# A four-layer transformer on one core: shorter routing arithmetic, another order of norm passes behind the causal output, and transposes of both batches at once

### Which function is being tuned?

```python
def _route(xf, router_w, e_bias):
    S = xf.shape[0]
    scores = jax.nn.sigmoid(xf @ router_w.T)
    sb = scores + e_bias
    epg = E // G
    grp = jax.lax.top_k(sb.reshape(S, G, epg), K // TG)[0].sum(-1)
    gidx = jax.lax.top_k(grp, TG)[1]
    gmask = jnp.zeros((S, G), bool).at[jnp.arange(S)[:, None], gidx].set(True)
    emask = jnp.repeat(gmask, epg, axis=1)
    masked = jnp.where(emask, sb, -jnp.inf)
    topk_idx = jax.lax.top_k(masked, K)[1]
    w = jnp.take_along_axis(scores, topk_idx, axis=1)
    w = w / (w.sum(-1, keepdims=True) + 1e-20)
    return (topk_idx, w)
...
shared = jax.nn.silu(xf @ sh_gate_w) * (xf @ sh_up_w) @ sh_down_w
...
h = jax.nn.silu(g) * u
o = jax.lax.ragged_dot(h, down_w, group_sizes)
o = o * w.reshape(-1)[order][:, None]
routed = jnp.zeros_like(xf).at[tok].add(o)
return (shared + routed).reshape(Bq, Tq, Cq)
```

### What was edited?

In the causal output stage, the variance pass of chunk 0 and the centring pass of chunk 1 are issued in the middle of the last chunk's eight products, and the second variance pass moves ahead of the third centring pass. In the routing, the comparison of groups is a difference written to two PSUM banks and two merged operations on it; the kept groups are applied by one minimum with a limit per group (very large for kept, very negative for dropped); picking the chosen experts' scores is one merged operation. The last weighting writes two halves, each with the same 512 tokens of both batches side by side, so that 8 transposes of 128x128 do the work of 16 of 128x64. They stand ahead of the last of the 8 shared parts, and stores and first loads go by halves of each batch.

```diff
@@ -1084,14 +1084,22 @@
             pe.wait_ge(*ready(c))
             for i in range(parts):
                 last = pe.matmul(R.ps[:, c, :], w[:, i, :], rhs(i, c), start=(i == 0), stop=(i == parts - 1))
+                if parts > 2 and c == 3 and i == parts // 2:
+                    join.norm.variance(pe, 0)
+                    join.norm.centre(pe, 1)
             last.then_inc(proj, 1)
-            if c >= 2:
+            if c == 2 or c == 3 and parts <= 2:
                 join.norm.centre(pe, c - 2)
-            if c == 3:
+            if c == 3 and parts <= 2:
                 join.norm.variance(pe, 0)
-        join.norm.centre(pe, 2)
-        join.norm.variance(pe, 1)
-        join.norm.centre(pe, 3)
+        if parts <= 2:
+            join.norm.centre(pe, 2)
+            join.norm.variance(pe, 1)
+            join.norm.centre(pe, 3)
+        else:
+            join.norm.variance(pe, 1)
+            join.norm.centre(pe, 2)
+            join.norm.centre(pe, 3)
         join.norm.variance(pe, 2)
         if not join.last_later:
             join.norm.variance(pe, 3)
@@ -1716,7 +1724,7 @@
     sb = lambda n, s, d=F32: ctx.enter_context(nc.sbuf_tensor("ex_" + n, s, d))
     sem = lambda n: nc.alloc_semaphore("ex_" + n)
     w_dram = nc.dram_tensor("ex_w_dram", [E, N], F32, kind="Internal").ap()
-    wT = sb("wT", [E, N])
+    wT = sb("wT", [B * E, T])
     wb = sb("wb", [128, 2, N])
     rw, bias, before, shw = W.rw, W.bias, W.before, W.shw
     score = sb("score", [128, TB, E])
@@ -1724,9 +1732,10 @@
     hi, lo = sb("hi", [128, TB * GRP, 4]), sb("lo", [128, TB * GRP, 4])
     t1, t2 = sb("t1", [128, TB * GRP, 4]), sb("t2", [128, TB * GRP, 4])
     grp = sb("grp", [128, TB, GRP])
-    gt, eq = sb("gt", [128, TB, GRP * GRP]), sb("eq", [128, TB, GRP * GRP])
+    eq = sb("eq", [128, TB, GRP * GRP])
     rank = sb("rank", [128, TB, GRP])
-    keep, drop = sb("keep", [128, TB, GRP]), sb("drop", [128, TB, GRP])
+    limit = sb("limit", [128, TB, GRP])
+    paired = sb("paired", [128, TB // B, B, E])
     masked = sb("masked", [128, TB, E])
     left = sb("left", [128, TB, E])
     top = sb("top", [128, TB, 8])
@@ -1739,6 +1748,7 @@
     sh_g, sh_u, sh_silu, sh_copied, sh_hid, sh_down = (
         sem("sh_" + n) for n in ("g", "u", "silu", "copied", "hid", "down"))
     SH = 2 * NC
+    SH_FIRST = 7
 
     wg, wu, wd = W.wg, W.wu, W.wd
     s = sb("s", [C, 2, CW])
@@ -1766,15 +1776,16 @@
 
         load(0, 0)
         load(1, 1)
-        for b in range(B):
-            sp.wait_ge(out_a, b + 1)
-            sp.wait_ge(out_d, b + 1)
-            sp.dma_start(w_dram[:, b * T:(b + 1) * T], wT[:, b * T:(b + 1) * T]).then_inc(w_stored[b], 16)
-        for b in range(B):
-            sp.wait_ge(w_stored[b], 16)
+        by_half = lambda x: x.rearrange("p (b h t) -> p b h t", b=B, h=2)
+        for h in range(2):
+            sp.wait_ge(out_d if h else out_a, 1)
+            for b in range(B):
+                sp.dma_start(by_half(w_dram)[:, b, h, :], wT[b * E:(b + 1) * E, h * CW:(h + 1) * CW]).then_inc(w_stored[h], 16)
+        for h in range(2):
+            sp.wait_ge(w_stored[h], 32)
             for e in range(2):
-                sp.dma_start(wb[e * EH:(e + 1) * EH, 0, b * T:(b + 1) * T],
-                             w_dram[e:e + 1, b * T:(b + 1) * T].broadcast_to([EH, T])).then_inc(w_first[b], 16)
+                sp.dma_start(by_half(wb[e * EH:(e + 1) * EH, 0, :])[:, :, h, :],
+                             by_half(w_dram[e:e + 1, :])[:, :, h, :].broadcast_to([EH, B, CW])).then_inc(w_first[h], 16)
         load_routed(1, 1)
         with sp.Fori(1, STEPS) as kk:
             for slot in range(2):
@@ -1807,7 +1818,7 @@
             pe.matmul(R.ps[:, i % 4, :], shw[:, 2, i // 4, :], shh[:, i % 2, :], start=(i < 4), stop=True,
                       skip_group_check=True).then_inc(sh_down, 1)
 
-        for i in range(SH):
+        def shared(i):
             if i:
                 pe.wait_ge(sh_silu, i)
             pe.matmul(R.ps[:, G_BANK, :], shw[:, 0, i // 4, :], h_chunk(R, i % 4), start=True, stop=True)\
@@ -1818,16 +1829,20 @@
                 .then_inc(sh_u, 1)
             if i:
                 shared_down(i - 1)
+
+        for i in range(SH_FIRST):
+            shared(i)
+        for h in range(2):
+            pe.wait_ge(weighed, h + 1)
+            for i in range(4):
+                last = pe.transpose(R.ps[:, 6 + h, i * 128:(i + 1) * 128],
+                                    paired[:, 4 * h + i].rearrange("p b e -> p (b e)"), R.ident[:])
+            last.then_inc(turned, 1)
+        for i in range(SH_FIRST, SH):
+            shared(i)
         shared_down(SH - 1)
-
-
         pe.wait_ge(sh_silu, SH)
         pe.wait_ge(sh_copied, SH)
-        pe.wait_ge(weighed, 1)
-        for tb in range(TB):
-            last = pe.transpose(R.ps[0:E, 4 + tb // 4, (tb % 4) * 128:(tb % 4 + 1) * 128], score[:, tb, :], R.ident[:])
-            if tb % 4 == 3:
-                last.then_inc(turned, 1)
 
         def down(kk, i):
 
@@ -1856,8 +1871,8 @@
                 if not first:
                     down(kk if i >= 2 else kk - 1, i - 2 if i >= 2 else i + 6)
 
-        pe.wait_ge(out_a, 2)
-        pe.wait_ge(out_d, 2)
+        pe.wait_ge(out_a, 1)
+        pe.wait_ge(out_d, 1)
         step(0, True)
         with pe.Fori(1, STEPS) as kk:
             step(kk)
@@ -1874,15 +1889,15 @@
         logits = R.ps[:, 0:2, :].rearrange("p a (t e) -> p (a t) e", e=E)
         act.activation(score[:], logits, ACT.Sigmoid).then_inc(scored, 1)
         for i in range(SH):
+            if i == SH_FIRST:
+                act.wait_ge(turned, 1)
+                act.activation(wT[:, 0:CW], R.ps[:, 6, :], ACT.Copy).then_inc(out_a, 1)
             act.wait_ge(sh_g, i + 1)
             if i >= 2:
                 act.wait_ge(sh_hid, i - 1)
             act.activation(shs[:, i % 2, :], R.ps[:, G_BANK, :], ACT.Silu).then_inc(sh_silu, 1)
             act.wait_ge(sh_u, i + 1)
             act.activation(shu[:, i % 2, :], R.ps[:, U_BANK, :], ACT.Copy).then_inc(sh_copied, 1)
-        for g in (0, 2):
-            act.wait_ge(turned, g + 1)
-            act.activation(wT[:, g * CW:(g + 1) * CW], R.ps[0:E, 4 + g, :], ACT.Copy).then_inc(out_a, 1)
 
         def step(kk, first=False):
             for i in range(8):
@@ -1934,24 +1949,22 @@
 
         own = grp[:].unsqueeze(3).broadcast_to([128, TB, GRP, GRP])
         other = grp[:].unsqueeze(2).broadcast_to([128, TB, GRP, GRP])
-        g4 = lambda x: x[:].rearrange("p t (a b) -> p t a b", a=GRP)
-        tt(g4(gt), other, own, ALU.is_gt)
-        tt(g4(eq), other, own, ALU.is_equal)
+        g4 = lambda x: x.rearrange("p t (a b) -> p t a b", a=GRP)
+        gt = R.ps[:, 6:8, :].rearrange("p a (t g) -> p (a t) g", g=GRP * GRP)
+        tt(g4(gt), other, own, ALU.subtract)
         dve.wait_ge(routed, n)
-        tt(eq[:], eq[:], before[:].unsqueeze(1).broadcast_to([128, TB, GRP * GRP]), ALU.mult)
+        after(dve.scalar_tensor_tensor(eq[:], gt, 0.0, before[:].unsqueeze(1).broadcast_to([128, TB, GRP * GRP]),
+                                       ALU.is_equal, ALU.mult))
         dve.wait_ge(routed, n)
-        tt(gt[:], gt[:], eq[:], ALU.add)
+        after(dve.scalar_tensor_tensor(gt, gt, 0.0, eq[:], ALU.is_gt, ALU.add))
         dve.wait_ge(routed, n)
         after(dve.tensor_reduce(rank[:], g4(gt), X_AXIS, ALU.add))
         dve.wait_ge(routed, n)
-        ts(keep[:], rank[:], 3.5, None, ALU.is_lt)
+        ts(limit[:], rank[:], 3.5, -4e37, ALU.subtract, ALU.mult)
         dve.wait_ge(routed, n)
-        ts(drop[:], keep[:], 1e38, -1e38, ALU.mult, ALU.add)
         e4 = lambda x: x[:].rearrange("p t (g e) -> p t g e", g=GRP)
         wide = lambda x: x[:].unsqueeze(3).broadcast_to([128, TB, GRP, 8])
-        tt(e4(masked), e4(sbias), wide(keep), ALU.mult)
-        dve.wait_ge(routed, n)
-        tt(e4(masked), e4(masked), wide(drop), ALU.add)
+        tt(e4(masked), e4(sbias), wide(limit), ALU.min)
         dve.wait_ge(routed, n)
 
         for tb in range(TB):
@@ -1960,9 +1973,7 @@
             dve.wait_ge(top_step, tb + 1)
             dve.match_replace(left[:, tb, :], top[:, tb, :], masked[:, tb, :], -2e38).then_inc(top_step, 1)
         dve.wait_ge(top_step, 2 * TB)
-        tt(left[:], left[:], masked[:], ALU.is_lt)
-        dve.wait_ge(routed, n)
-        tt(score[:], score[:], left[:], ALU.mult)
+        after(dve.scalar_tensor_tensor(score[:], left[:], -2e38, score[:], ALU.is_equal, ALU.mult))
         dve.wait_ge(routed, n)
         after(dve.tensor_reduce(tot[:], score[:], X_AXIS, ALU.add))
         dve.wait_ge(routed, n)
@@ -1970,10 +1981,12 @@
         dve.wait_ge(routed, n)
         after(dve.reciprocal(tot[:], tot[:]))
         dve.wait_ge(routed, n)
-        dve.tensor_tensor(score[:], score[:], tot[:].unsqueeze(2).broadcast_to([128, TB, E]), ALU.mult).then_inc(weighed, 1)
-        for g in (1, 3):
-            dve.wait_ge(turned, g + 1)
```

(11 more changed lines are left out.)

### What does the profiler show before the change?

One profiled execution on the slowest core, in us unless ns is written; L12 is line 12 of the kernel. 1 busy time (PEld: TensorE's weight loads), 2 busy tenths in 40 slices (PEclk: granted clock), 3 DMA queues, 4 the chain that ended last, 5 costly groups with the idle time before them and its releaser, 6 DMA issues. The chain is left out here.

```text
span 2350.4 us, 42571 instructions
## 1 busy us (share of the span) xinstructions
PE 2157.9 (92%) x16848; PEld 991.9 (42%) x16848; DVE 1641.0 (70%) x2066; ACT 1363.4 (58%) x2669; POOL 186.0 (8%) x371
## 2 busy tenths in 40 slices
PE   5899999999999689999989999999999979999999
PEld 2232333233334223222336666666666534444444
DVE  6999999999954699999465555555555365555553
ACT  3689888888883378988744444444444332222243
POOL 3000000000002400000000000000000020000000
PEclk7899999999999789999999999999999989999999
DMA  4000000001000200010000000000000005455420
GB/s 142 13 13 6 13 15 12 6 13 31 2 1 0 84 26 24 10 45 2 2 4 1 5 5 5 1 5 20 1 1 2 1 20 128 115 122 127 118 70 18
DMA packets 48100, 72.08 MB, mean 31 GB/s; under 512 B 10597, under 2 KB 35045, under 8 KB 43952
## 3 DMA queue, kind: packets, MB, share of 16 engines
q1 hardware_dynamic: 45908, 67.98, 11.1%
q10 hardware_dynamic: 668, 1.04, 0.1%
q0 software_dynamic: 1344, 0.52, 0.1%
HBM read 61.70 MB, written 7.88 MB: 30 GB/s over the span
## 5 line engine op out<-in xcount | busy, mean ns | idle before, releaser
L908 ACT ACTIVATE a0p<-ps 128x512 f32<-128x512 f32 x1024 | 541.9, 599 | 112.3 <-PE ps L812 97.8
L918 DVE TENSOR_REDUCE a0nm<-ps 128x2 f32<-128x1024 f32 x512 | 587.4, 1212 | 11.4 <-PE ps L792 9.2
L826 PE MATMUL ps<-a0p,a0vst 128*32 128x256 f32 x4096 | 327.8, 392 | 25.9 <-ACT a0p L908 14.2
L908 ACT ACTIVATE a1p<-ps 128x512 f32<-128x512 f32 x512 | 274.8, 596 | 68.5 <-PE ps L812 60.1
L918 DVE TENSOR_REDUCE a1nm<-ps 128x2 f32<-128x1024 f32 x256 | 294.8, 1213 | 11.3 <-PE ps L792 10.5
L812 PE MATMUL ps<-a0qm,a0k 32*128 32x512 bf16 x1024 | 273.5, 386 | 0.1
L1664 DVE TENSOR_REDUCE canm<-ps 128x1 f32<-128x128 f32 (+7 forms) x256 | 182.0, 753 | 115.2 <-PE ps L1501 114.6
L792 PE MATMUL ps<-a0k,a0q 32*128 32x512 bf16 x1024 | 203.4, 396 | 28.2 <-DVE a0nm L918 21.8
L1893 ACT ACTIVATE ex_s<-ps 128x512 f32<-128x512 f32 x128 | 76.4, 597 | 253.9 <-PE ps L1848 253.9
L1608 ACT ACTIVATE cap_long<-ps,canm 128x1024 f32<-128x1024 f32 (+3 forms) x128 | 121.4, 952 | 174.7 <-DVE canm L1664 174.7
L792 PE MATMUL ps<-a1k,a1q 64*128 64x512 bf16 x512 | 150.1, 404 | 26.5 <-DMA a1k<-a1mask 14.5
(11 more groups left out here) (306 smaller groups left out, 2689.6 us busy)
## 6 DMA issues: line engine op xcount, KB each, us to landing
ex_wb<-ex_w_dram SPq DMA_DIRECT2D x62, 512.0 KB, 6.2
a0parts<-a0parts_sb SPq DMA_DIRECT2D x8, 384.0 KB, 3.6
a1parts<-a1parts_sb SPq DMA_DIRECT2D x8, 384.0 KB, 3.5
f2wg<-in_ex_gate SPq DMA_DIRECT2D x32, 64.0 KB, 1.8
f2wu<-in_ex_up SPq DMA_DIRECT2D x32, 64.0 KB, 1.9
f2wd<-in_ex_down SPq DMA_DIRECT2D x32, 64.0 KB, 1.9
mod_w<-in_L_wmod SPq DMA_DIRECT2D x4, 384.0 KB, 6.1
a0q<-a0parts SPq DMA_DIRECT2D x62, 24.0 KB
```

The lines of the kernel that those rows point to most:

```text
L826: last = pe.matmul(R.ps[32 * j:32 * j + 32, 6, cols], vst[:, g, s, j * HG // 4, :], p[:, s % 2, j, cols], start=(g == 0 and s == 0 and hal ...
L908: act.activation(p[:, s % 2, e, :], R.ps[:, score_bank(n), :], ACT.Exp).then_inc(exp_done, 1)
L918: dve.tensor_reduce(nm[:, u % 2, tb, 2 - 2 * z:4 - 2 * z, hf], R.ps[:, bank:bank + 2, :], X_AXIS, ALU.max, negate=True).then_inc(bank_free, 1)
```

### How long did it take before?

| | |
|---|---|
| median of 3 runs | 2354.3 us (2353.8 to 2354.41) |
| time of the profiled execution | 2352.25 us |
| its span | 2350.4 us, 42571 instructions |
| TensorE (PE) busy | 2157.9 us (92%) |
| VectorE (DVE) busy | 1641.0 us (70%) |
| ScalarE (ACT) busy | 1363.4 us (58%) |
| GpSimd (POOL) busy | 186.0 us (8%) |
| mean granted TensorE clock | 0.975 of full speed |

### Did it help?

New time over old: 0.9967, so close to no change.

| | before | changed |
|---|---|---|
| median | 2353.86 us (6 runs, 2351.58 to 2354.41) | 2346.28 us (6 runs, 2341.97 to 2349.32) |
| ratio, 95% interval | | 0.9967 [0.9956, 0.9978] |
| profiled execution, its span | 2352.25 us, 2350.4 us | 2346.99 us, 2345.1 us |

The account below looks back on a forecast made before the run. Two dependent chains, VectorE routing while TensorE runs dry, were taken to set the time. First gate 5.5 or 3.2 us earlier plus 2.3 us from the ramp gave 7.8 or 5.5 us; forecast 2347.5 us, 8 in 10 between 2344.5 and 2350.8.

Parts of the forecast that it names:

- TensorE waits for VectorE, and the experts run without a break behind it, so an earlier start is kept: At the experts' start, 1933.82 us: TensorE idles 8.45 us for the weighted scores, then issues without a break; the rest moves along.
- Group scores to masking saves 5 us: In VectorE's routing: twelve microseconds become six operations, four of 1.2 us and two short, with one collision kept; saves 5 us.
- the collision of 1 us: In VectorE's routing: one operation still collides with GpSimd and costs near 1 us more.
- The strongest way to end slower: Routing: each PSUM operation costs a microsecond more, VectorE saves only 3 us, time 2356 us; slower was given 0.03.
- The last residual of the causal output starts 1.9 us earlier, and the norm order gives 1.2 us: End of causal output: first norm chunk finishes inside the third product; ScalarE's in-order work gives part back, leaving 1.2 us.
- Transposes at 1921.4 in 1.8 us: Behind the routing: transposes start 8 us earlier, at 1921.4, and eight of them take 1.8 us instead of 3.59.
- TensorE's idle shrinks to about 4 us: Before the transposes: TensorE's idle, 8.45 us before the change, shrinks to about 4 us.
- a gain of 7.8 and one of 5.5 us: First gate near 1928.3 with a full clock or 1930.6 with a low one; with 2.3 us more, 7.8 or 5.5 us.
- One shared part behind the transposes returns about 5 us: Between transposes and first gate: one shared part now follows the transposes and returns about 5 us, 7 at the low clock.
- The weights arrive just in time: At the experts' start: weights stored from 1923.4 reach VectorE before 1932; before, they took 8 us, with 1.71 us waited.

### Why was the prediction right, and where its steps missed?

The forecast was 2347.5 us, 6.8 us down from 2354.3; measured were 2346.28 us against 2353.86, 7.6 us down, ratio 0.9967 [0.9956, 0.9978]. **The main cause is VectorE's shorter routing chain, on whose end the experts' start hangs.** The kernel before with only the new arithmetic gained 6.45 us from the third chunk's residual to the experts' first down product, out of the whole change's 7.71, and took 2344.78 us against 2352.90 for the kernel before beside it. The changed kernel with only the old arithmetic put back took 2353.06 us, 1.0001 [0.9992, 1.0011] of the time before.

- *TensorE waits for VectorE, and the experts run without a break behind it, so an earlier start is kept.* Right: 7.71 us at the first down product, 7.72 at the last.
- *Group scores to masking saves 5 us: six operations, four of 1.2 us and two short, one of them lengthened by near 1 us because GpSimd works beside it (a collision).* The path was right, and two terms missed in opposite ways. The stretch fell from 12.05 us (1906.46 to 1918.51) to 6.58 us (1904.96 to 1911.54), 5.47 us. Five of the six operations took 1.22 to 1.23 us and only one was short (0.23), so the six alone took 6.58 us where about 6 were taken; and the collision of 1 us didn't come. That the two nearly cancel is partly luck. Of the 5.47 us, 2.94 are three collisions gone: before, three operations of 1.23 us had taken 2.29, 2.17 and 2.17 us; the rest is fewer operations. Two of the new ones are spared because the comparison lies in PSUM: with it in SBUF they took 2.17 and 2.33 us at the same times beside GpSimd's products, and the transposes started 2.13 us later. The third, the masking, still reads two SBUF operands; it was spared by its time, as it began at 1910.28, ahead of the product of 1911.01, which took 1.62 us instead of 1.26. The Trainium skill (SBUF — State Buffer, Who interferes with whom) has it that a VectorE instruction with two SBUF inputs contends with a GpSimd instruction that reads SBUF, one with at most one does not; this pair of runs agrees.
- *The strongest way to end slower: every operation on PSUM costs a microsecond more, the shared part stands wholly behind the transposes, and the time is 2356 us.* Those operations cost nothing more: they took 1.22 to 1.23 us. The price was too high as well: with the old arithmetic put back, which puts the transposes 7.05 us later and leaves the shared part wholly behind them, the changed kernel took 2353.06 us and not more than before. The Trainium skill (VectorE: DVE Perf Modes, The perf-mode tier table) lists `tensor_tensor` in fp32 at the same tier from SBUF and from PSUM; the trace agrees, as the first comparison of groups took 1.23 us written to SBUF before and 1.23 us written to PSUM after.
- *The last residual of the causal output starts 1.9 us earlier, and the norm order gives 1.2 us.* Right within its size: counted from the third chunk's residual, the last one moved 2.1 us, and with the old order put back the routing started 1.37 us later. The last residual had stood behind a norm application that itself waited 10.07 us; in the new order that wait is 7.98 us.
- *Transposes at 1921.4 in 1.8 us.* Measured 1920.55 and 1.97 us, all of it at the low clock.
- *TensorE's idle shrinks to about 4 us, and whether the clock still falls decides between a gain of 7.8 and one of 5.5 us.* This step missed in both halves. The idle was 6.74 us, and the forecast's own terms give nearly that: before, the work that stays ahead of the transposes ended at 1916.03 us (the down product that starts at 1915.01), 1.2 us earlier is 1914.8, and the transposes were put at 1921.4, 6.6 us behind. About 4 comes out if only the 2.6 us of one part move behind the transposes (8.45 less 6.8 plus 2.6); what moves is 4.9 us of the old stretch (1916.03 to 1920.96), with two down products and a wait for GpSimd in it. The clock did fall to the 1.2 GHz level at about 1917.6 us, yet the kernel got the larger sum: third gate product at 1931.72 instead of 1939.56, 7.84 us. The two cases were drawn too sharply. The low level ended at about 1924.4, and behind the transposes only the last shared part's gate pair (1.92 us for 1.02) and a bit of its up pair (1.22) were slow; behind them TensorE waits 1.22 us for GpSimd anyway. The first gate came at 1928.29, the figure foretold for a full clock, and that is partly luck: the transposes started 0.85 us sooner than foretold, and the shared part behind them took 5.98 us, where 5 had been taken for a full clock and 7 for a low one.
- *One shared part behind the transposes returns about 5 us.* The cost was real (5.98 us), but it bought nothing: with all parts ahead of the transposes, the first down product came 1.80 us earlier, though the clock fell there as well and the weights were waited for 2.21 us. The forecast took this cost as given and didn't ask if it was needed.
- *The weights arrive just in time.* Right: first store at 1922.33 (1923.4 foretold), first weighted product at 1931.00, no wait. In three kernels that did wait for the weights (the one before, the one with the new arithmetic alone, the one with all shared parts ahead), 7.7 to 8.0 us lay between first store and first weighted product. That transport looks like the next floor: with the old transposes but the rest new, one execution had TensorE dry for 2.77 us, though one slow load issue had a part in it.

The parts don't add up: arithmetic alone gives 6.45 us of the 7.71, while everything else without it gives 0.42. The new transposes and halves, read from two profiles that have all shared parts ahead and differ in nothing else, gain 2.4 us at the first down product, with one slow load issue in the kernel that has the old ones; the part kept behind them gives 1.8 us back. The whole runs show no gain from any of this: 2344.78 us with the arithmetic alone, 2345.48 with arithmetic and norm order, 2344.14 with all but the part behind, 2346.28 for the whole change. Only the arithmetic's gain is shown in the time itself.

The profiled execution shows only 5.3 us less span. The missing 2.5 us went in the last feed-forward stage, with the same instructions: two groups of eight products there took 6.32 and 6.76 us instead of 5.40 and 5.14, and the granted clock averaged 0.77 over 30 us, 0.89 in the profile before.

### What carries over to other kernels?

When a matrix engine waits at the end of a serial chain of small vector operations, count the chain's operations and their collisions first; reordering the work around it gained next to nothing here while the chain stayed long. Put an intermediate that only VectorE touches into free PSUM banks when GpSimd works beside it on SBUF: two 1.23 us operations were kept from growing to 2.17 and 2.33 us. Work kept back to fill a gap is worth something only if nothing else can fill it; compare it with what the next stage could already run (here, putting it ahead again brought the first down product 1.80 us forward in one profile).

### What did the runs show of the hardware?

- With all shared parts ahead of the transposes, TensorE had only 2.43 us of unbroken idle time there, with a down product and a gap of 1.22 us before it, and its granted clock fell all the same, to 0.50 in the microsecond from 1923 us; the first gate pair then took 2.05 us. How long the low level lasts differs between like kernels: until about 3.9 us behind the start of the transposes in the changed one, 6.0 us in the one with only the norm order undone.
- Where a collision falls, either engine may pay. Before, VectorE's operation at 1909.93 kept its 1.23 us and the GpSimd product that started 0.01 us behind it took 2.34 us instead of 1.26. With the comparison in SBUF it was the other way round: VectorE's operation started 0.01 us behind the product, at 1908.42, and took 2.33 us, while the product kept its 1.26. Before, three operations that began inside a product took 2.17 to 2.29 us themselves.
- The last feed-forward stage ran at a mean clock of 0.77 to 0.94 with the same code, which took 2.5 us from the gain in one profile: more than some parts of this change are worth.
